# Opening loads of a gated cross-attention and expert kernel put in another order, with Pool's fills split in two

## The chip, the cores and the metric

One core of a Trainium2 chip runs the whole kernel. The metric is the device time of one execution in microseconds, the median over several executions.

## The reference, cut to what matters

The inputs are x (4 sequences of 512 rows of 256 numbers) and a context (4 sequences of 1601 rows of 192 numbers). The layer is gated cross-attention with 16 heads of 16 numbers, then a mixture of 8 routed experts and a shared one.

```
def _L0_xattn_ref(x, y, Wq, bq, Wk, bk, Wv, bv, W1, b1, W2, b2):
    q = (x @ Wq + bq).reshape(B, N, NUM_HEADS, HEAD_DIM)
    k = (y @ Wk + bk).reshape(B, M, NUM_HEADS, HEAD_DIM)
    v = (y @ Wv + bv).reshape(B, M, NUM_HEADS, HEAD_DIM)
    scores = jnp.einsum('bnhd,bmhd->bhnm', q, k) * scale
    attn = jax.nn.softmax(scores, axis=-1)
    out = jnp.einsum('bhnm,bmhd->bnhd', attn, v).reshape(B, N, IMAGE_DIM)
    h = jax.nn.relu(out @ W1 + b1)
    return h @ W2 + b2
...
x = x + jnp.tanh(g_xattn[0]) * _L0_xattn_ref(_layernorm(x, axis=-1), ctx_768, ...)
x = x + jnp.tanh(g_ffn[0]) * _L0_ffn_ref(_layernorm(x, axis=-1), ...)
return x
```

## The kernel before, in words

The kernel has two stages. `attention` goes through 16 units, one for each of the 4 sequences and each group of 4 heads, and `experts` does the mixture of experts after it. The change touches only the opening of `attention`, which prepares the first sequence.

Five instruction streams are written out by hand and meet at semaphores. `schedule()` gives the order of the work of TensorE, VectorE and ScalarE: a list `first`, a list `early`, then steps of the main loop. `first` begins with K0 (the job "K" of dt 0, block 0: Wk times the first 402 context columns), the two transposes XT of the normalised x, K1 (block 1), Q0 (Wq times x) and more key blocks. ScalarE takes each block out of PSUM with its bias, rounded, into `parts`; VectorE then makes the rest, the part that rounding lost (L984 for queries, L991 for keys).

From `parts`, SP assembles by DMA the operands of the scores, a key stack `kst[i]` and a query stack `qst[i]`. There are three pairs of stacks, NKB = 3, used in turn by the units. Each pair must have been filled by Pool first, with 1.0 and 0.0, since the loads write only three rows in four. The first stack is moved in three steps in `load_first_stacks` (L441, L445, L449): half of the keys after K1, the queries after Q0, the rest of the keys after block 3. TensorE's first score matmul (L826) waits for the first two. VectorE takes the maxima of the score tiles (L952), and only when those of a unit are known do the exponentials begin.

The opening before the change, stream by stream:

- SP (L428 to L433): front columns of the context in two loads, x of sequence 0, then the rest of the context; then it waits for `pool_ready` 3 and for K1, and moves the first stacks. After them come x of sequence 1 (L417), the second stacks and the row of maxima.
- ACT's DMA queue: Wk in three pieces, bk, Wq and bq (L600), counted on one semaphore `qk_loaded` (6 loads); then twelve loads (L612), Wv in three pieces, bv, W1, W2, b1, b2, two gates, Wr and rb, on `w_loaded`. After the twelve issues ScalarE loads its table (L614).
- Pool: small constants, the ones column of `vp` (L503), all three pairs of stacks (L505, L506), `pool_ready` 3; then the reciprocal root of the variance of x in two instructions (L289 veps, L291 rstd).
- VectorE: statistics of x (L906, L909), a wait for all of `qk_loaded`, then, once rstd is there, the normalisation of x into `xn` (L930).
- TensorE: waits for `pool_ready` 2 (the identity matrix) and all of `qk_loaded`, then goes through `first` and `early`. Keys of blocks 0 and 1 wait for `ctx_begun` (two loads), the others for `ctx_loaded`; the first value job waits for `w_loaded`.

Of the kernel before, what the change touches and what calls it, by code (L numbers as in the profile page):

```python
# [22 lines left out]
F32 = mybir.dt.float32  # L23
# [4 lines left out]
P = 128  # L28
B, N, D = 4, 512, 256
M, C = 1601, 192  # L30
H, HD = 16, 16
# [6 lines left out]
NT = N // P  # L38
# [25 lines left out]
NKB = 3  # L64
# [8 lines left out]
VW = HD + 1  # L73
# [220 lines left out]
def attention(nc, I, x1, stats, mv, veps, power, rstd, tg, ident, rows_dram,  # L294
              parts, cold, c0_lo, shared, halves):
    xn2, xn2T, wgu_s, wd_s, wr, rb, logit = shared
# [11 lines left out]
    for u, mt, _, jobs in steps:  # L308
        m = MT * u + mt
# [23 lines left out]
    with ExitStack() as ctx:  # L333
# [3 lines left out]
        def sem(name):  # L337
            return ctx.enter_context(nc.semaphore(name))
# [7 lines left out]
        gates = sb("gates", [P, 2])  # L346
        wq = halves.wq
        wk0_lo, wv0_lo, wk1_lo, wv1_lo = (halves.w_rest[:, i * D:(i + 1) * D] for i in range(4))
        wk0, wv0, wk1, wv1 = (halves.w_kv[:, i * D:(i + 1) * D] for i in range(4))
        bq, bk, b1 = sb("bq", [P, 2]), sb("bk", [P, 2]), sb("b1", [P, F1 // P])  # L350
        b2 = sb("b2", [P, D])
# [27 lines left out]
        x_loaded, w_loaded = [sem(f"x_loaded{b}") for b in range(B)], sem("w_loaded")  # L379
        qk_loaded = sem("qk_loaded")  # L380
        ctx_loaded = sem("ctx_loaded")
# [23 lines left out]

        QK_LOADS, W_LOADS = 6, 12
        STACK_LOADS, ROW_LOADS = 16 * 6, 16
# [7 lines left out]
        def _(sp):  # L415
            def load_x(b):
                sp.dma_start(x1[:, b * NT:(b + 1) * NT, :],  # L417
                             I["x"][b].rearrange("(t p) d -> p t d", p=P)).then_inc(x_loaded[b], 16)
# [7 lines left out]

            cut = KCUT[2]
            sp.dma_start(c0[:, 0:cut], I["ctxT"][0, 0:P, 0:cut]).then_inc(ctx_begun, 16)  # L428
            sp.dma_start(c1[0:C - P, 0:cut], I["ctxT"][0, P:C, 0:cut]).then_inc(ctx_begun, 16)
            load_x(0)  # L430
            for dst, r0, r1 in ((c0, 0, P), (c1, P, C)):
# [33 lines left out]
            def load_rows(u):  # L465
                sp.wait_ge(free_dve, freed["MX", u])
                sp.dma_start(qst[u % NKB][ROWS - 1:P:ROWS].rearrange("j p n -> j (p n)").bitcast(F32),
                             mneg[:].bitcast(F32)).then_inc(row_loaded[u % NKB], 16)

            sp.wait_ge(pool_ready, 3)  # L470
            load_first_stacks()
            load_x(1)
            load_stacks(1)
# [23 lines left out]
        def _(pool):  # L497
# [4 lines left out]
                                    pattern=[[-1, P]], channel_multiplier=1).then_inc(pool_ready, 1)  # L502
            nc.gpsimd.memset(vp[:, :, :, :, HD:VW].rearrange("p c m h o -> p (c m h) o"), 1.0)  # L503
            for i in range(NKB):
                nc.gpsimd.memset(kst[i][:].bitcast(F32), 1.0)  # L505
                last = nc.gpsimd.memset(qst[i][:].bitcast(F32), 0.0)  # L506
            last.then_inc(pool_ready, 1)
            first_at, second_at = (1, 2, 3, 5), (4, 6, 7)

            def make_rstd(b):  # L510
                rstd_on_pool(nc, pool, slice(b * NT, (b + 1) * NT), mv, veps, rstd, power, var_ready, first_at[b],
                             rstd_ready, 2 * b)
# [26 lines left out]

            make_rstd(0)  # L540
            pool.wait_ge(tanh_done, 1)
            pool.wait_ge(w_loaded, 16 * W_LOADS)
# [52 lines left out]
        def _(act):  # L595
            for dst, src in ((wk0[:], I["Wk"][0:P, :]), (wk1[0:C - P, :], I["Wk"][P:C, :]),
                             (wk1[C - P:P, :], I["Wk"][P:C, :]), (bk[:], I["bk"]),
                             (wq[:], I["Wq"].rearrange("(k p) n -> p k n", p=P)),
                             (bq[:], I["bq"])):
                act.dma_start(dst, src).then_inc(qk_loaded, 16)  # L600
            act.wait_ge(pool_ready, 1)
            for dst, src in ((wv0[:], I["Wv"][0:P, :]), (wv1[0:C - P, :], I["Wv"][P:C, :]),
                             (wv1[C - P:P, :], I["Wv"][P:C, :]), (bv[:], I["bv"]),
                             (w1[:], I["W1"].rearrange("(k p) n -> p k n", p=P)),
                             (w2[:], I["W2"].rearrange("(k p) n -> p k n", p=P)),
                             (b1[:], I["b1"]),
                             (b2[:], I["b2"].partition_broadcast(P)),
                             (gates[:, 0:1], I["g_xattn"].partition_broadcast(P)),
                             (gates[:, 1:2], I["g_ffn"].partition_broadcast(P)),
                             (wr[:], I["WrT"].rearrange("(k p) e -> p k e", p=P)),  # L610
                             (rb[:], I["rb"].partition_broadcast(P))):
                act.dma_start(dst, src).then_inc(w_loaded, 16)  # L612
            act.wait_ge(qk_loaded, 16 * QK_LOADS)
            nc.scalar.activation(warm[:], power[:], ACT.Identity)  # L614

            def take_pv(u):
# [82 lines left out]
        def _(pe):  # L699
# [29 lines left out]
            def do(job):  # L729
# [8 lines left out]
                elif kind == "Q":  # L738
                    _, b, dt = job
                    pe.wait_ge(free_act, freed["XT", b, 1])  # L740
                    for k in range(2):
# [117 lines left out]
            pe.wait_ge(padded, 1)  # L859
            pe.wait_ge(qk_loaded, 16 * QK_LOADS)  # L860
            for item in first + early:
# [29 lines left out]
        def _(dve):  # L891
# [32 lines left out]
            first_statistics()  # L924
            dve.wait_ge(qk_loaded, 16 * QK_LOADS)

# [652 lines left out]
```

## Time and profile before

| what | value |
|---|---|
| median of 3 executions | 1067.67 us (1067.33 to 1072.71) |
| the profiled execution | 1069.49 us |
| its span in the profile | 1067.70 us |
| TensorE matmul busy | 1024.8 us, 96% of the span |
| VectorE busy | 678.3 us, 64% |
| ScalarE busy | 604.6 us, 57% |
| Pool busy | 204.1 us, 19% |

The span runs from the first to the last instruction of the profiled execution; its own time of 1069.49 us has some 1.8 us around that. A matmul row counts as busy while its operands stream, so a busy TensorE need not be at its peak. In a timeline each row is a run of like instructions: start in us, length in us, engine, line, operation, what is written and read, how many, and in brackets the idle time of the engine before it and what ended that.

### The profile page before, as it was taken

Reading aid. Unit: us, or ns where it says so; the run is one execution under the profiler, and the core shown is the slowest. Engines: PE = TensorE matmul, PEld = TensorE weight load, DVE = VectorE, ACT = ScalarE, POOL = GpSimd, SP = SyncE. Lnnn points to the kernel's source line nnn. Section 1 sums busy time; section 2 is a strip of 40 time slices with the busy share of each in tenths; the row PEclk is TensorE's granted clock in tenths of the full one; section 3 lists DMA queues with packets and bytes.
Section 4 is the critical chain, followed back from the end, with each engine's and each line's share of the span. In section 5 each row is a group of like instructions: output and inputs, shape, how many; then the busy total and the mean of one; then the engine's idle time right before and its main releaser. Section 6 shows DMA issues by size and latency. Waiting matters only on the chain. (4 is left out here: it accounts for less than half of the span.)

```text
span 1067.7 us, 15608 instructions
## 1 busy us (share of the span) xinstructions
PE 1024.8 (96%) x5729; PEld 548.0 (51%) x5729; DVE 678.3 (64%) x923; ACT 604.6 (57%) x1120; POOL 204.1 (19%) x212
## 2 busy tenths in 40 slices
PE   5889999999999999999999999998899999999997
PEld 2443444433544434444533353333565888888874
DVE  3989786896677798578788678521487322233326
ACT  2137777777677777577788667774326222322221
POOL 5017500007200003600000030020002234333310
PEclk9989999999999999999999999999999999999999
DMA  6450230430203313203033020110680011111107
GB/s 168 114 140 27 59 63 1 123 63 1 62 2 62 82 43 62 43 21 62 1 62 62 1 62 1 60 60 1 204 289 25 26 50 56 51 54 50 51 25 241
DMA packets 38282, 70.15 MB, mean 66 GB/s; under 512 B 6849, under 2 KB 23361, under 8 KB 38209
## 3 DMA queue, kind: packets, MB, share of 16 engines
q1 hardware_dynamic: 30832, 56.42, 20.4%
q0 software_dynamic: 3744, 10.23, 3.1%
q10 hardware_dynamic: 3632, 2.51, 0.9%
q8 instruction: 48, 0.79, 0.3%
q14 instruction: 26, 0.20, 0.1%
HBM read 33.70 MB, written 9.31 MB: 40 GB/s over the span
## 5 line engine op out<-in xcount | busy, mean ns | idle before, releaser
L679 ACT ACTIVATE probs<-ring_ps 128x512 f32<-128x512 f32 (+1 forms) x832 | 443.1, 597 | 138.2 <-PE ring_ps L839 133.3
L952 DVE TENSOR_REDUCE mpart<-s_ps 128x2 f32<-128x1024 f32 x384 | 458.0, 1221 | 85.8 <-PE s_ps L826 85.8
L839 PE MATMUL ring_ps<-qst,kst 64*128 64x512 f32 (+1 forms) x832 | 233.3, 465 | 3.9 <-ACT probs L679 3.3
L854 PE MATMUL pv_ps<-probs,vp 128*32 128x512 f32 (+2 forms) x1664 | 222.3, 607 | 0.7 <-ACT probs L679 0.7
L839 PEld LDWEIGHTS ring_ps<-qst,kst 64*128 64x128 f32 (+1 forms) x832 | 100.8, 181 | 218.3 <-ACT probs L679 111.1
L826 PE MATMUL s_ps<-kst,qst 63*128 63x512 f32 (+1 forms) x1024 | 182.4, 400 | 8.4 <-DVE mpart L952 7.0
L826 PEld LDWEIGHTS s_ps<-kst,qst 63*128 63x128 f32 x1024 | 92.2, 186 | 69.5 <-DVE mpart L952 43.6
L1163 ACT ACTIVATE h_sb<-gu_ps 128x512 f32<-128x512 f32 x55 | 32.8, 597 | 150.7 <-PE gu_ps L1288 150.7
L1458 DVE TENSOR_TENSOR h_sb<-h_sb,gu_ps 128x512 f32<-128x512 f32 x55 | 37.8, 687 | 119.3 <-ACT h_sb L1163 119.2
L289 POOL TENSOR_SCALAR veps<-mv 128x4 f32<-128x4 f32 x8 | 1.9, 231 | 535.9 <-DVE mv L921 285.7
L1308 PE MATMUL y_ps<-wd,hT 128*128 x312 | 73.8, 379 | 0.0
L1154 POOL DMA_INDIRECT picked<-ysb,target x39 | 38.5, 987 | 131.9 <-DVE ysb L1490 131.9
L854 PEld LDWEIGHTS pv_ps<-probs,vp 128*32 128x32 f32 (+2 forms) x1664 | 32.5, 107 | 59.4 <-issue 45.2
L1288 PE MATMUL gu_ps<-wgu_lo,xb_hi 128*128 x156 | 61.2, 392 | 0.0
L1288 PE MATMUL gu_ps<-cold,parts 128*128 128x512 f32 x128 | 59.3, 609 | 1.1 <-PEq L333 1.1
L1308 PEld LDWEIGHTS y_ps<-wd,hT 128*128 128x128 f32 x312 | 56.2, 190 | 6.0
L1141 POOL DMA_INDIRECT xb<-rows,token x39 | 40.9, 1050 | 69.5 <-DVE token L1439 48.5
L1169 ACT ACTIVATE xb_hi<-t_ps 128x256 fp32r<-128x256 f32 x39 | 14.9, 383 | 51.3 <-PE t_ps L1260 51.3
L1288 PEld LDWEIGHTS gu_ps<-cold,parts 128*128 128x128 f32 x128 | 24.6, 195 | 26.6 <-issue 26.0
L1490 DVE COPY ysb<-y_ps 128x256 f32<-128x256 f32 x39 | 16.6, 425 | 33.1 <-PE y_ps L1308 33.1
L651 ACT ACTIVATE vp<-ring_ps 128x512 f32<-128x512 f32 (+1 forms) x28 | 15.9, 567 | 34.2 <-PE ring_ps L716 34.2
L1297 PEld LDWEIGHTS ht_ps<-ident,h_sb 128*128 128x128 f32 x220 | 27.4, 140 | 13.1 <-issue 7.4
(196 smaller groups left out, 1135.9 us busy)
## 6 DMA issues: line engine op xcount, KB each, us to landing
kst<-parts SPq DMA_DIRECT2D x45, 401.0 KB, 5.5
qst<-parts SPq DMA_DIRECT2D x48, 128.0 KB, 4.5
wgu<-in_WgT SPq DMA_DIRECT2D x16, 256.0 KB, 7.9
wgu<-in_WuT SPq DMA_DIRECT2D x16, 256.0 KB, 7.9
wd<-in_WdT SPq DMA_DIRECT2D x8, 512.0 KB, 9.7
wgu<-picked SPq DMA_DIRECT2D x8, 512.0 KB, 7.3
cold<-in_ctxT SPq DMA_DIRECT2D x3, 800.5 KB, 4.1
cold<-in_ctxT SPq DMA_DIRECT2D x6, 400.2 KB, 6.0
```

The source lines that it names most:

```text
L679: nc.scalar.activation(probs[0:w, m % NPB, h, :], ring_ps[0:w, bank(("st", idx)), :], ACT.Exp, scale=SCALE).then_inc(exp_done, 1)
L826: last = nc.tensor.matmul(out, qst[u % NKB][rows, p, i * P:(i + 1) * P], kst[u % NKB][rows, p, keys], start=True, stop=True)
L839: nc.tensor.matmul(ring_ps[0:w, bank(("st", idx)), :], kst[u % NKB][rows, h // 2, mt * P:mt * P + w], qst[u % NKB][rows, h // 2, :], start ...
L854: last = nc.tensor.matmul(pv_ps[32 * h:32 * h + c1 - c0, :], values[:, c0:c1], probs[0:w, m % NPB, h, :], start=(mt == 0), stop=(mt == MT ...
L952: nc.vector.tensor_reduce(mpart[:, :, p, t, q], s_ps[:, n % NSP], AX.X, ALU.max).then_inc(s_free, 1)
L1141: pool.indirect_dma_start(xb[:, r % NXB, :], None, rows_dram[:], bass.IndirectOffsetOnAxis(ap=token[:, r:r + 1], axis=0)).then_inc(xb_load ...
L1154: pool.indirect_dma_start(picked_dram[:], bass.IndirectOffsetOnAxis(ap=target[:, r:r + 1], axis=0), ysb[:, r % NXB, :], None).then_inc(y_s ...
L1163: nc.scalar.activation(h_sb[:, i % 2, :], gu_ps[:, i % 2, 0, :], ACT.Silu).then_inc(silu_done, 1)
L1288: last = nc.tensor.matmul(gu_ps[:, i % 2, f, :], x, w, start=(n == 0), stop=(n == len(products) - 1))
L1297: last = nc.tensor.transpose(ht_ps[:, i % 2, k * P:(k + 1) * P], h_sb[:, i % 2, k * P:(k + 1) * P], ident[:])
L1308: last = nc.tensor.matmul(y_ps[:, 0:D], hT[:, i % 2, k, :], w, start=(k == 0), stop=(k == FK - 1))
L1458: nc.vector.tensor_tensor(h_sb[:, i % 2, :], h_sb[:, i % 2, :], gu_ps[:, i % 2, 1, :], ALU.mult).then_inc(h_ready, 1)
```

## The change

The loads of the opening are put in another order and partly on another queue. x of sequence 0 is first on SP's queue, ahead of the context. bk and bq are first on ACT's queue, then Wk; these five count on a new semaphore `wk_loaded`, and Wq alone on `qk_loaded`. TensorE and VectorE wait for `wk_loaded` where they waited for `qk_loaded`, and the query jobs of sequence 0 wait for `qk_loaded`. The twelve other loads go from ACT's queue to SP's, behind the rest of the context and ahead of the first stacks, with W1 and W2 last. ScalarE's first small activation, which brings its table in, no longer waits for the loads. Pool fills one pair of stacks at the start; the other two pairs and `vp` are filled after rstd, once all four row tiles of x are normalised (`xn_ready`). A fourth count of `pool_ready` tells that, and SP waits for it ahead of x of sequence 1 and the second stacks.

```diff
--- before.py
+++ after.py
@@ -377,7 +377,7 @@
         gb2 = sb("gb2", [P, D])
 
         x_loaded, w_loaded = [sem(f"x_loaded{b}") for b in range(B)], sem("w_loaded")
-        qk_loaded = sem("qk_loaded")
+        wk_loaded, qk_loaded = sem("wk_loaded"), sem("qk_loaded")
         ctx_loaded = sem("ctx_loaded")
         ctx_begun = sem("ctx_begun")
         half_loaded = sem("half_loaded")
@@ -403,7 +403,7 @@
         gated = sem("gated")
         rows_stored = sem("rows_stored")
 
-        QK_LOADS, W_LOADS = 6, 12
+        WK_LOADS, QK_LOADS, W_LOADS = 5, 1, 12
         STACK_LOADS, ROW_LOADS = 16 * 6, 16
         def stacks(u):
 
@@ -425,9 +425,9 @@
                     sp.dma_start(dst[:, M:MP], I["ctxT"][b, r0:r1, 2 * M - MP:M]).then_inc(ctx_loaded, 16)
 
             cut = KCUT[2]
+            load_x(0)
             sp.dma_start(c0[:, 0:cut], I["ctxT"][0, 0:P, 0:cut]).then_inc(ctx_begun, 16)
             sp.dma_start(c1[0:C - P, 0:cut], I["ctxT"][0, P:C, 0:cut]).then_inc(ctx_begun, 16)
-            load_x(0)
             for dst, r0, r1 in ((c0, 0, P), (c1, P, C)):
                 sp.dma_start(dst[0:r1 - r0, cut:M], I["ctxT"][0, r0:r1, cut:M]).then_inc(ctx_loaded, 16)
                 sp.dma_start(dst[0:r1 - r0, M:MP], I["ctxT"][0, r0:r1, 2 * M - MP:M]).then_inc(ctx_loaded, 16)
@@ -467,8 +467,21 @@
                 sp.dma_start(qst[u % NKB][ROWS - 1:P:ROWS].rearrange("j p n -> j (p n)").bitcast(F32),
                              mneg[:].bitcast(F32)).then_inc(row_loaded[u % NKB], 16)
 
+            for dst, src in ((wv0[:], I["Wv"][0:P, :]), (wv1[0:C - P, :], I["Wv"][P:C, :]),
+                             (wv1[C - P:P, :], I["Wv"][P:C, :]), (bv[:], I["bv"]),
+                             (gates[:, 0:1], I["g_xattn"].partition_broadcast(P)),
+                             (gates[:, 1:2], I["g_ffn"].partition_broadcast(P)),
+                             (b2[:], I["b2"].partition_broadcast(P)),
+                             (b1[:], I["b1"]),
+                             (wr[:], I["WrT"].rearrange("(k p) e -> p k e", p=P)),
+                             (rb[:], I["rb"].partition_broadcast(P)),
+                             (w1[:], I["W1"].rearrange("(k p) n -> p k n", p=P)),
+                             (w2[:], I["W2"].rearrange("(k p) n -> p k n", p=P))):
+                sp.dma_start(dst, src).then_inc(w_loaded, 16)
+
             sp.wait_ge(pool_ready, 3)
             load_first_stacks()
+            sp.wait_ge(pool_ready, 4)
             load_x(1)
             load_stacks(1)
             load_rows(0)
@@ -500,11 +513,8 @@
             pool.wait_ge(pool_ready, 1)
             nc.gpsimd.affine_select(out=ident[:], in_=ident[:], compare_op=ALU.not_equal, fill=1.0, base=0,
                                     pattern=[[-1, P]], channel_multiplier=1).then_inc(pool_ready, 1)
-            nc.gpsimd.memset(vp[:, :, :, :, HD:VW].rearrange("p c m h o -> p (c m h) o"), 1.0)
-            for i in range(NKB):
-                nc.gpsimd.memset(kst[i][:].bitcast(F32), 1.0)
-                last = nc.gpsimd.memset(qst[i][:].bitcast(F32), 0.0)
-            last.then_inc(pool_ready, 1)
+            nc.gpsimd.memset(kst[0][:].bitcast(F32), 1.0)
+            nc.gpsimd.memset(qst[0][:].bitcast(F32), 0.0).then_inc(pool_ready, 1)
             first_at, second_at = (1, 2, 3, 5), (4, 6, 7)
 
             def make_rstd(b):
@@ -538,6 +548,12 @@
                                             ALU.subtract, ALU.mult).then_inc(xn2_ready, 1)
 
             make_rstd(0)
+            pool.wait_ge(xn_ready, NT)
+            for i in range(1, NKB):
+                nc.gpsimd.memset(kst[i][:].bitcast(F32), 1.0)
+                nc.gpsimd.memset(qst[i][:].bitcast(F32), 0.0)
+            nc.gpsimd.memset(vp[:, :, :, :, HD:VW].rearrange("p c m h o -> p (c m h) o"), 1.0
+                             ).then_inc(pool_ready, 1)
             pool.wait_ge(tanh_done, 1)
             pool.wait_ge(w_loaded, 16 * W_LOADS)
             nc.gpsimd.tensor_scalar(gb2[:], b2[:], tg[:, 0:1], None, ALU.mult).then_inc(gated, 1)
@@ -593,25 +609,13 @@
 
         @block.scalar
         def _(act):
-            for dst, src in ((wk0[:], I["Wk"][0:P, :]), (wk1[0:C - P, :], I["Wk"][P:C, :]),
-                             (wk1[C - P:P, :], I["Wk"][P:C, :]), (bk[:], I["bk"]),
-                             (wq[:], I["Wq"].rearrange("(k p) n -> p k n", p=P)),
-                             (bq[:], I["bq"])):
-                act.dma_start(dst, src).then_inc(qk_loaded, 16)
+            for dst, src in ((bk[:], I["bk"]), (bq[:], I["bq"]), (wk0[:], I["Wk"][0:P, :]),
+                             (wk1[0:C - P, :], I["Wk"][P:C, :]), (wk1[C - P:P, :], I["Wk"][P:C, :])):
+                act.dma_start(dst, src).then_inc(wk_loaded, 16)
+            act.dma_start(wq[:], I["Wq"].rearrange("(k p) n -> p k n", p=P)).then_inc(qk_loaded, 16)
             act.wait_ge(pool_ready, 1)
-            for dst, src in ((wv0[:], I["Wv"][0:P, :]), (wv1[0:C - P, :], I["Wv"][P:C, :]),
-                             (wv1[C - P:P, :], I["Wv"][P:C, :]), (bv[:], I["bv"]),
-                             (w1[:], I["W1"].rearrange("(k p) n -> p k n", p=P)),
-                             (w2[:], I["W2"].rearrange("(k p) n -> p k n", p=P)),
-                             (b1[:], I["b1"]),
-                             (b2[:], I["b2"].partition_broadcast(P)),
-                             (gates[:, 0:1], I["g_xattn"].partition_broadcast(P)),
-                             (gates[:, 1:2], I["g_ffn"].partition_broadcast(P)),
-                             (wr[:], I["WrT"].rearrange("(k p) e -> p k e", p=P)),
-                             (rb[:], I["rb"].partition_broadcast(P))):
-                act.dma_start(dst, src).then_inc(w_loaded, 16)
-            act.wait_ge(qk_loaded, 16 * QK_LOADS)
             nc.scalar.activation(warm[:], power[:], ACT.Identity)
+            act.wait_ge(wk_loaded, 16 * WK_LOADS)
 
             def take_pv(u):
                 act.wait_ge(pv_done, MT * (u + 1))
@@ -737,6 +741,8 @@
                         last = nc.tensor.transpose(slot[:, t * P:(t + 1) * P], xn[:, t, dt * P:(dt + 1) * P], ident[:])
                 elif kind == "Q":
                     _, b, dt = job
+                    if b == 0:
+                        pe.wait_ge(qk_loaded, 16 * QK_LOADS)
                     pe.wait_ge(free_act, freed["XT", b, 1])
                     for k in range(2):
                         last = nc.tensor.matmul(slot, wq[:, k, dt * P:(dt + 1) * P], xnT[:, k, :],
@@ -857,7 +863,7 @@
 
             pe.wait_ge(pool_ready, 2)
             pe.wait_ge(padded, 1)
-            pe.wait_ge(qk_loaded, 16 * QK_LOADS)
+            pe.wait_ge(wk_loaded, 16 * WK_LOADS)
             for item in first + early:
                 if item[0] == "S":
                     score(item)
@@ -922,7 +928,7 @@
                     last.then_inc(var_ready, 1)
 
             first_statistics()
-            dve.wait_ge(qk_loaded, 16 * QK_LOADS)
+            dve.wait_ge(wk_loaded, 16 * WK_LOADS)
 
             def normalise():
                 dve.wait_ge(rstd_ready, 2)
```

## Rows read from the trace of the kernel before

**Rows 1.** Windows: busy us of PE, PEld, DVE, ACT, POOL; then granted clock, DMA share, GB/s.

```profile
0.00:12.00 12.00, 0.02 (x1) 0.05 (x1) 3.67 (x10) 0.00 (x0) 11.16 (x13) 1.00 0.88 232
13.00:14.00 1.00, 1.00 (x2) 0.45 (x2) 0.00 (x0) 0.79 (x2) 0.92 (x3) 1.00 1.07 353
40.00:60.00 20.00, 17.29 (x82) 9.76 (x83) 19.73 (x19) 2.39 (x4) 0.00 (x0) 1.00 0.01 1
100.00:140.00 40.00, 39.97 (x247) 16.78 (x245) 31.84 (x34) 30.92 (x58) 20.52 (x20) 1.00 0.20 42
```

**Rows 2.** Timeline of TensorE, 11 to 30 us: start, us, instruction, idle before.

```profile
11.98 3.02 PE L757 MATMUL ring_ps<-cold,w_kv 128*128 128x402 f32 x4 [11.98 <-DMA bq<-in_bq]
16.05 1.97 PE L737 MATMUL ring_ps<-ident,xn 128*128 128x128 f32 x8 [1.05 <-DVE xn L930]
17.81 2.39 PE L757 MATMUL ring_ps<-cold,w_kv 128*128 128x402 f32 x4
20.04 1.88 PE L742 MATMUL ring_ps<-xnT,wq 128*128 128x512 f32 x4
21.75 5.55 PE L757 MATMUL ring_ps<-cold,w_kv 128*128 128x400 f32 x16
28.62 0.73 PE L826 MATMUL s_ps<-kst,qst 63*128 63x512 f32 x4 [1.32 <-DMA qst<-parts]
```

**Rows 3.** DMA issues, 0 to 16 us: KB each, us from issue to landing.

```profile
w<-in_W ACTq DMA_DIRECT2D x2, 512.0 KB, 7.7
x<-in_x SPq DMA_DIRECT2D x1, 512.0 KB, 7.4
cold<-in_ctxT SPq DMA_DIRECT2D x1, 402.0 KB, 4.1
...
cold<-in_ctxT SPq DMA_DIRECT2D x1, 201.0 KB, 4.7
...
w_kv<-in_Wk ACTq DMA_DIRECT2D x2, 64.0 KB, 4.3
...
bq<-in_bq ACTq DMA_DIRECT2D x1, 1.0 KB, 8.2
```

**Rows 4.** Timeline of Pool, 0 to 70 us.

```profile
1.53 0.82 POOL L503 MEMSET vp<- 128x416 f32 x1
2.20 2.82 POOL L505 MEMSET kst<- 128x3208 f32 x1
4.97 0.94 POOL L506 MEMSET qst<- 128x1024 f32 x1
...
13.12 0.25 POOL L289 TENSOR_SCALAR veps<-mv 128x4 f32<-128x4 f32 x1
```

**Rows 5.** Timeline of VectorE, 0 to 22 us.

```profile
9.32 1.41 DVE L906 BATCH_NORM_STATS2 stats<-x 128x6 f32<-128x256 f32 x4 [6.15 <-DMA x<-in_x]
10.76 0.38 DVE L909 BATCH_NORM_AGGREGATE mv<-stats 128x2 f32<-128x6 f32 x4
14.61 1.38 DVE L930 TENSOR_SCALAR xn<-x,mv,rstd 128x256 f32<-128x256 f32 x4 [3.47 <-POOL rstd L291]
```

**Rows 6.** Timeline of SP's queue, 0 to 34 us: issues of DMAs.

```profile
0.79 0.39 SPq L428 DMA_DIRECT2D cold<-in_ctxT  x1
...
1.86 0.82 SPq L417 DMA_DIRECT2D x<-in_x  x1
...
4.30 0.60 SPq L433 DMA_DIRECT2D cold<-in_ctxT  x1
21.66 1.90 SPq L441 DMA_DIRECT2D kst<-parts  x3
...
28.51 0.97 SPq L417 DMA_DIRECT2D x<-in_x  x1
```

**Rows 7.** Timeline of ACT, 0 to 14 us: first and last of twelve moved loads.

```profile
4.10 1.96 ACTq L612 DMA_DIRECT2D w_kv<-in_Wv  x3
...
10.52 1.74 ACTq L612 DMA_DIRECT2D rb<-in_rb  x1
```

## The prediction

> **What bounds the kernel now.** I first read the busy time by stretch [rows 1]. From 100 to 140 us TensorE is busy for 39.97 of 40 us: the long middle is bound by TensorE, and a change to the opening can move it in time but not shorten it. From 40 to 60 us VectorE is busy for 19.73 of 20 us, on the maxima of the first score tiles. From 0 to 12 us TensorE does nothing, while the DMA engines are 88% busy and Pool fills for 11.16 us. So only what lies ahead of the first score matmul can be gained, and it is gained once.
>
> Second, TensorE in order of time [rows 2]. It starts at 11.98 us, released by the landing of bq, the last of the six loads behind the one semaphore qk_loaded. It makes the first key block (K0) in 3.02 us, stands for 1.05 us until VectorE has normalised x, turns x (XT), makes the second key block (K1) and the first query block (Q0). The first score matmul comes at 28.62 us, released by the landing of the query stack. After it VectorE sets the pace, and nothing there waits for a load from HBM: the row of 40 to 60 us shows no DMA traffic. I therefore take the first score as the hinge: what it gains, the end gains.
>
> Third, what comes before these starts. The landings [rows 3]: x landed 7.4 us after its issue, the front columns of the context (402 and 201 KB) after 4.1 and 4.7 us. Pool [rows 4] fills vp and then three pairs of kst and qst, one pair of which stands there, and reaches veps only at 13.12 us. VectorE [rows 5] had the variances at 10.76 + 0.38 = 11.14 us, so x waited some 2 us for Pool. SP [rows 6] ends its opening loads at 4.30 + 0.60 = 4.90 us and issues the first key stack at 21.66 us, as soon as K1 is split; the first score follows 6.96 us later.
>
> **The change, part by part.** *TensorE's start.* The biases are now first on ACT's queue, and K0 waits for them, Wk and the context's front, no longer for Wq. At 0.65 us an issue (1.96 us for three [rows 7]) the fifth load of ACT's queue goes out at 0.79 + 4 x 0.65 = 3.4 us; with the 4.3 us that two of the Wk pieces took to land [rows 3] that makes 7.7 us, so the context is the later of the two. The context's front is now third on SP's queue, behind x. Upper end: the third of the same three loads landed at 1.86 + 7.4 = 9.3 us [rows 3, 6]. Lower end: the second piece of the front landed at 1.23 + 4.7 = 5.9 us when x was not ahead of it (its issue stands right behind the 0.79 + 0.39 us of the first piece), and x adds 512 KB, which at the 353 GB/s of 13 to 14 us [rows 1] is 1.5 us: 7.4 us. The same bytes cross the same queue, so the upper end is the nearer row; I take 9.0 us and, with the 0.1 us from x's landing at 9.26 to its first reader at 9.32 us [rows 5], a start at 9.1 us. K0 ends at 12.1 us.
>
> *Normalisation.* x is first in SP's queue, issued at 0.79 us. Landing: 4.1 us x 512/402 = 5.2 us after issue as the lower end, the old 7.4 us as the upper one: 6.0 to 8.2 us. I take 6.2 us, for a load in first place is what the 402 KB row was. Statistics take 1.82 us (9.32 to 11.14 us [rows 5]). Pool by then is idle: without vp it starts the one pair at 1.5 us, and 2.82 + 0.94 us [rows 4] end near 5.3 us. From veps to xn is 1.49 us (13.12 to 14.61 us), and xn takes 1.38 us [rows 4, 5]. The rows are ready at 6.2 + 0.1 + 1.82 + 0.1 + 1.49 + 1.38 = 11.1 us, 1.0 us under the end of K0. So the pause of 1.05 us goes, and XT starts at 12.15 us in place of 16.05 us: **-3.9 us**. If x takes the full 8.2 us, XT starts at 13.15 us, -2.9 us.
>
> *TensorE's clock.* Over the opening the granted clock reads 1.00 although the durations show two levels: K0's four matmuls of 402 columns take 3.02 us, the sixteen of 400 columns from 21.75 us on 5.55 us, 0.35 us each [rows 2]. The first is the 1.2 GHz level, the second 2.4 GHz. K1 has both, 2.39 us for four. The engine had rested for 1.05 us before XT, and the higher level came in K1. Without that rest it may come earlier relative to the work: at best XT (16.05 to 17.81 us) takes 0.9 us in place of 1.8 and K1 (17.81 to 20.04 us) 1.4 in place of 2.2, -1.7 us; at worst nothing, 0 us. I take **-1.0 us**, because K0, XT and K1 now make one unbroken run. The Trainium skill (TensorE: Matmul & The Clock Gate, section on the HAM clock gate) says that the slow clock is the default and that sustained matmul activity releases it. By that rule the term would be near -1.7 us and the whole change near -5.6 us; the rows of K0 and K1 agree that the start is slow, and no row yet shows an unbroken start.
>
> *Queues.* SP now issues 12 more loads before its first stack. On ACT's queue these took from 4.10 to 12.26 us, 8.2 us, 1.74 us of it on the last [rows 7]. SP would be through at 4.90 + 8.2 = 13.1 us, and it needs to be free at 21.66 - 4.9 = 16.8 us: cover 3.7 us, cost 0. W1 and W2 (1 MB) go out last, near 11.9 and 12.5 us; ahead of them everything else was issued by then, so at 353 GB/s they are down by some 16 us, before the first stack moves. If they take the 7.7 us from issue to landing of before [rows 3], they hold the queue until 20.2 us, and the stacks behind them start late: 0 to +2.3 us, taken as 0 because the queue ahead of them has drained. Their readers, the values, come some 20 us later. ACT is free for its table load 8 us sooner, which nothing waited for. Wq, last of ACT's six, has at the worst the 8.2 us of bq [rows 3] from 4.1 us on, 12.3 us; Q0 needs it near 15 us, for it started at 20.04 us [rows 2]: 0.
>
> *Pool's second fill.* Two pairs and vp are 2 x 3.76 + 0.82 = 8.3 us [rows 4], from 11.1 to 19.4 us. SP waits for it before the load of x(1), the second stacks and the row of maxima behind that; it gets there at 28.51 - 4.9 = 23.6 us [rows 6], cover 4.2 us: 0. That VectorE slows Pool or is slowed is bounded by the statistics at 9.32 us, which ran beside a fill at 0.35 us each.
>
> **Sum.** -3.9 - 1.0 = **-4.9 us**. The profiled execution took 1069.49 us around a span of 1067.70 us, 1.8 us above the median of the runs, 1067.67 us. It would go to 1064.6 us; the median to **1062.8 us**, -0.46%. A measurement of this kernel tells about 0.5%, 5.3 us, from no change.
>
> **The rivals.** (a) *Context early and clock early.* The front lands at its lower end, K0 ends at 10.6 us, xn at 11.1 us sets XT (-4.9 us), and the clock gives -1.6 us: -6.5 us, 1061.2 us. For it: the biases are tiny, and x now shares the engines with them instead of with Wk. Against: the DMA engines were already 88% busy from 0 to 12 us, so order moves bytes but adds none. It is also what the skill's rule on the clock would lead to. (b) *A transfer in the way.* x or W2 is late as bounded above: -4.9 + 2.3 = -2.6 us, or -2.9 us and no clock gain: near 1065 us. (c) *SP's issuing becomes the bound, and the kernel is slower.* If each of the 12 moved loads took the 1.74 us of ACT's last one, because the queue is full, SP would be at 4.90 + 20.9 = 25.8 us when the first stack is due, against 21.66 us before: +4.1 us, 1071.8 us. It decides from a mean of (21.66 - 4.90) / 12 = 1.40 us an issue on; SP's own seven opening loads took 4.1 us together, 0.59 us each, which is against it. (d) *The change does not do what it says*: the DMA engines share their time so that context and x land together at the old 11.8 us whatever the order: 0 us, 1067.7 us. Against it, the first load landed at 4.9 us.
>
> **How the numbers follow.** Forecast 0.47, its own range -3.9 us (no help from the clock) to -5.6 us; (a) 0.32; (b) 0.12; (c) 0.04; (d) 0.05. Faster by over 0.5% is (a) and the upper edge of the forecast, 0.40; within 0.5% is the rest of the forecast, (b) and (d), 0.56; slower is (c), 0.04. The range takes in forecast and (a) with its unknown ends, and (b): 1060.0 to 1065.8 us. It leaves out (c) and (d) and the far edge of (a).
>
> **What would show it.** Right: the first matmul near 9.1 us, released by the context and not by bq; XT right behind K0 with no pause; Pool's veps right behind the variances, near 8 us; the first key stack issued near 16.8 us and the first score near 23.7 us; from there each row of the middle some 4.9 us earlier. Wrong: a first matmul after 10 us, XT waiting for xn, SP busy with W1 or W2 when K1 is split, the first score more than 7 us behind the stack's issue, or a shift at the first score that is not found again at 100 us.

## The result, and the profile after

The changed kernel took 1067.47 us, the median of 22 runs (1063.77 to 1071.86), the kernel before 1071.53 us, the median of 22 (1067.33 to 1080.36). The ratio of their runs is put at 0.9956, 95% interval 0.9941 to 0.9971: 4.7 us, 0.44%, less. The medians themselves lie 4.06 us apart. That is near the -4.9 us of the forecast in size and sign, and yet the measured time lies outside the stated range, because before's median of 22 runs stands 3.9 us above that of the three runs shown ahead of the prediction. The profiled execution of the changed kernel took 1071.86 us, the longest of its runs, so its span says nothing of the gain.

The timeline of TensorE in the changed kernel, 5 to 30 us (start, us, instruction, idle time before and what ended it), answers to [rows 2]:

```profile
9.36 3.02 PE L763 MATMUL ring_ps<-cold,w_kv 128*128 128x402 f32 x4 [9.36 <-DMA w_kv<-in_Wk]
12.18 1.29 PE L741 MATMUL ring_ps<-ident,xn 128*128 128x128 f32 x8
13.88 1.62 PE L763 MATMUL ring_ps<-cold,w_kv 128*128 128x402 f32 x4 [0.41 <-DVE parts L997]
...
17.05 5.55 PE L763 MATMUL ring_ps<-cold,w_kv 128*128 128x400 f32 x16
23.97 0.73 PE L832 MATMUL s_ps<-kst,qst 63*128 63x512 f32 x4 [1.37 <-DMA qst<-parts]
```

The first matmul comes 2.62 us sooner, XT follows K0 without a pause, and the first score comes at 23.97 in place of 28.62 us: -4.65 us. Two things are new. K0 is released by Wk, no longer by a bias. And K1 now waits 0.41 us for VectorE to take the rest of K0, the part that rounding lost, out of its bank (the three PSUM banks of these jobs are used in turn, and XT has the other two).

What was issued and when it landed (KB each, us from issue to landing), against [rows 3]:

```profile
...
x<-in_x SPq DMA_DIRECT2D x1, 512.0 KB, 3.9
...
cold<-in_ctxT SPq DMA_DIRECT2D x1, 201.0 KB, 5.4
...
w_kv<-in_Wk ACTq DMA_DIRECT2D x2, 64.0 KB, 5.9
...
bq<-in_bq ACTq DMA_DIRECT2D x1, 1.0 KB, 4.8
```

The timelines of Pool and VectorE, against [rows 4, 5]:

```profile
4.24 0.95 POOL L517 MEMSET qst<- 128x1024 f32 x1
6.64 0.25 POOL L289 TENSOR_SCALAR veps<-mv 128x4 f32<-128x4 f32 x1 [1.46 <-DVE mv L915]
...
10.59 2.77 POOL L553 MEMSET kst<- 128x3208 f32 x1 [2.56 <-DVE xn L936]
...
17.80 0.83 POOL L555 MEMSET vp<- 128x416 f32 x1
```

```profile
4.72 1.41 DVE L912 BATCH_NORM_STATS2 stats<-x 128x6 f32<-128x256 f32 x4 [1.55 <-DMA x<-in_x]
6.16 0.38 DVE L915 BATCH_NORM_AGGREGATE mv<-stats 128x2 f32<-128x6 f32 x4
9.14 1.38 DVE L936 TENSOR_SCALAR xn<-x,mv,rstd 128x256 f32<-128x256 f32 x4 [2.60 <-DMA w_kv<-in_Wk]
```

Pool has its first pair filled at 5.19 us and waits for the variances, not they for Pool. The normalisation begins at 9.14 us, and its row names Wk as what it waited for: VectorE stands in its program at the wait for the five loads, with rstd there since 8.02 us. SP's queue, against [rows 6]:

```profile
0.79 0.45 SPq L417 DMA_DIRECT2D x<-in_x  x1
...
10.31 0.95 SPq L480 DMA_DIRECT2D w<-in_W  x2
16.96 1.90 SPq L441 DMA_DIRECT2D kst<-parts  x3
...
23.87 0.99 SPq L417 DMA_DIRECT2D x<-in_x  x1
```

It is through with all its loads at 10.31 + 0.95 = 11.26 us, issues the first stack at 16.96 us, and finds Pool's second fill done (17.80 + 0.83 = 18.63 us) when it needs it at 23.87 us.

From there on the question is what TensorE's clock does. The granted clock is 1.00 at the 2.4 GHz level and 0.50 at the 1.2 GHz level; for a whole run it is the mean. Windows of the changed kernel, TensorE alone (length, busy us, granted clock, DMA share, GB/s):

```profile
33.00:36.50 3.50, 2.05 (x10) 1.00 0.58 113
36.60:39.90 3.30, 3.30 (x11) 0.50 0.03 7
64.00:67.30 3.30, 2.18 (x10) 1.00 0.98 305
67.40:74.10 6.70, 6.37 (x27) 0.50 1.07 263
674.00:691.90 17.90, 16.09 (x99) 1.00 0.27 89
692.00:698.70 6.70, 6.24 (x25) 0.50 0.00 0
729.50:736.30 6.80, 4.44 (x29) 1.00 0.00 0
736.40:743.10 6.70, 4.96 (x12) 0.50 0.00 0
...
797.80:801.20 3.40, 3.40 (x32) 1.00 0.00 0
```

Six times the clock falls to 0.50: in the four stretches shown, from 801.3 to 804.6 us, and once more from some 828.2 us on. Five of the six follow a stretch in which TensorE was busy for only part of the time: 2.05 of 3.50 us before 36.6 us, 2.18 of 3.30 before 67.4, 16.09 of 17.90 before 692, 4.44 of 6.80 before 736.4, 1.46 of 3.40 before 828. The sixth does not: ahead of 801.3 us TensorE reads as busy for 3.40 of 3.40 us, with matmuls of 40 columns. In the profiled run of before the clock falls only twice, from 70.8 to 77.5 us and at that same work at 801.3 us; the stretches at 36.6, 692 and 736 us were at 1.00:

```profile
36.60:39.90 3.30, 2.38 (x11) 1.00 0.97 200
692.00:698.70 6.70, 5.62 (x35) 1.00 0.02 8
736.40:743.10 6.70, 4.07 (x18) 1.00 0.00 0
801.30:804.60 3.30, 3.30 (x6) 0.50 0.00 0
```

Followed along the run, the changed kernel is 4.66 us ahead at VectorE's first maximum (24.53 against 29.19 us), 3.47 us at Pool's gb row behind the first low stretch (62.89 against 66.36 us), 3.5 us at 100 us (maxima at 97.04 against 100.56 us), and 0.87 us behind at the first gated product of the experts (761.60 against 760.73 us), after the two stretches at 692 and 736 us. So these two profiles differ by their clock more than by the change.

### The profile page after: what moved, and what is told of

It is laid out like the page before. It is cut to its first block and busy times, and to the rows that moved or that the text cites. A ratio compares the mean times of both kernels' runs of the same rounds, so it can differ in the third digit from the quotient of the medians.

```text
span 1070.1 us, 15609 instructions
## 1 busy us (share of the span) xinstructions
PE 1030.8 (96%) x5729; PEld 551.1 (51%) x5729; DVE 678.2 (63%) x923; ACT 604.5 (56%) x1120; POOL 204.2 (19%) x212
## 3 DMA queue, kind: packets, MB, share of 16 engines
q10 hardware_dynamic: 1392, 1.05, 0.4%
## 5 line engine op out<-in xcount | busy, mean ns | idle before, releaser
L860 PE MATMUL pv_ps<-probs,vp 128*32 128x512 f32 (+1 forms) x1664 | 223.6, 610 | 0.7 <-ACT probs L683 0.7
L1294 PE MATMUL gu_ps<-gate_hi,xb_hi 128*128 x78 | 34.1, 437 | 0.2 <-DVE h_sb L1464 0.2
```

What stands on the lines that cost most here:

```text
L860: last = nc.tensor.matmul(pv_ps[32 * h:32 * h + c1 - c0, :], values[:, c0:c1], probs[0:w, m % NPB, h, :], start=(mt == 0), stop=(mt == MT ...
L1294: last = nc.tensor.matmul(gu_ps[:, i % 2, f, :], x, w, start=(n == 0), stop=(n == len(products) - 1))
```

## Experiments

The first score of one and the same opening repeats to about 0.4 us from profile to profile (23.97, 24.21 and 24.37 us in three profiles of the changed opening), while whole times spread over 8 us; a single load can vary more, Wq by a microsecond from issue to landing. So the parts of the change are read from the start of the first score, which stood at 28.62 us before and at 23.97 us after, and times are compared only where a kernel has many runs.

**The two halves alone.** First the load order and waits, with Pool filling everything first:

```diff
...
-            nc.gpsimd.memset(kst[0][:].bitcast(F32), 1.0)
-            nc.gpsimd.memset(qst[0][:].bitcast(F32), 0.0).then_inc(pool_ready, 1)
+            nc.gpsimd.memset(vp[:, :, :, :, HD:VW].rearrange("p c m h o -> p (c m h) o"), 1.0)
+            for i in range(NKB):
+                nc.gpsimd.memset(kst[i][:].bitcast(F32), 1.0)
+                last = nc.gpsimd.memset(qst[i][:].bitcast(F32), 0.0)
+            last.then_inc(pool_ready, 1)
...
```

> The changed load order and waits, but Pool fills all three pairs of stacks and vp first, as before. Theory (both halves are needed, since Pool ends its fills near 13.1 us): first matmul near 9.4 us as in the changed kernel, but xn starts only near 14.6 us, XT near 16.0 us behind a pause of some 3.6 us, and the first score comes at 28.3 to 28.9 us: nearly nothing of the 4.65 us is left. Rival (the load order alone carries the gain): first score before 26 us.

Its TensorE:

```profile
9.59 3.02 PE L759 MATMUL ring_ps<-cold,w_kv 128*128 128x402 f32 x4 [9.59 <-DMA w_kv<-in_Wk]
16.05 1.97 PE L737 MATMUL ring_ps<-ident,xn 128*128 128x128 f32 x8 [3.45 <-DVE xn L932]
...
29.15 0.73 PE L828 MATMUL s_ps<-kst,qst 63*128 63x512 f32 x4 [1.16 <-DMA qst<-parts]
```

Nothing is left: K0 is early, but XT stands for 3.45 us behind Pool, and the first score is 0.5 us later than before the change: behind a rest of 3.45 us, in place of 1.05, the higher clock came later (K1 took 2.89 us, against 2.39). Then Pool's split alone, in the kernel before:

```diff
...
-            for i in range(NKB):
-                nc.gpsimd.memset(kst[i][:].bitcast(F32), 1.0)
...
+            nc.gpsimd.memset(kst[0][:].bitcast(F32), 1.0)
...
+            pool.wait_ge(xn_ready, NT)
+            for i in range(1, NKB):
+                nc.gpsimd.memset(kst[i][:].bitcast(F32), 1.0)
...
```

> Pool's split alone, with the old loads and waits. Theory: x lands at 9.3 us, the first matmul waits for bq until 12.0 us, VectorE waits for the same loads, and xn is ready near 13.4 us, before K0 ends at 15.0 us; so only the pause of 1.05 us goes, with what the unbroken run gives back of the clock: first score between 26.0 and 27.6 us. Rival (Pool's fill was what held the opening): first score before 25 us.

```profile
11.99 3.02 PE L761 MATMUL ring_ps<-cold,w_kv 128*128 128x402 f32 x4 [11.99 <-DMA bq<-in_bq]
14.80 1.91 PE L741 MATMUL ring_ps<-ident,xn 128*128 128x128 f32 x8
...
26.80 0.74 PE L830 MATMUL s_ps<-kst,qst 63*128 63x512 f32 x4 [1.38 <-DMA qst<-parts]
```

-1.8 us, as expected: the pause goes, the start stays. The halves alone give +0.5 and -1.8 us, together -4.65 us; each opens what the other leaves shut.

**The waits and places of single loads.** K0, and VectorE ahead of the normalisation, waiting for Wq as well:

```diff
...
-        WK_LOADS, QK_LOADS, W_LOADS = 5, 1, 12
+        WK_LOADS, W_LOADS = 6, 12
...
-            act.dma_start(wq[:], I["Wq"].rearrange("(k p) n -> p k n", p=P)).then_inc(qk_loaded, 16)
+            act.dma_start(wq[:], I["Wq"].rearrange("(k p) n -> p k n", p=P)).then_inc(wk_loaded, 16)
...
```

> The changed kernel, but K0 waits for Wq too, as before. Wq landed at 3.53 + 7.5 = 11.0 us in the changed kernel. Theory (the split of the wait is worth what lies between Wk's landing at 9.3 us and Wq's): first matmul near 11.2 us, first score near 25.5 us, 1.5 us later than 23.97 us. Rival (another load would hold K0 anyway): first score within 0.4 us of 23.97 us.

```profile
12.08 3.02 PE L761 MATMUL ring_ps<-cold,w_kv 128*128 128x402 f32 x4 [12.08 <-DMA wq<-in_Wq]
...
27.21 0.73 PE L830 MATMUL s_ps<-kst,qst 63*128 63x512 f32 x4 [1.36 <-DMA qst<-parts]
```

The theory held in kind, but the price is 3.2 us and not 1.5. About 1 us of it is that Wq, issued at the same time, landed near 12 us here and at 11.0 us in the changed kernel's profile; the rest is the wait itself, and 0.5 us behind K0's start. So the separate wait for Wq is worth some 2 to 3 us, about half of the gain or more. Next, Wk ahead of the biases:

```diff
-            for dst, src in ((bk[:], I["bk"]), (bq[:], I["bq"]), (wk0[:], I["Wk"][0:P, :]),
-                             (wk1[0:C - P, :], I["Wk"][P:C, :]), (wk1[C - P:P, :], I["Wk"][P:C, :])):
+            for dst, src in ((wk0[:], I["Wk"][0:P, :]), (wk1[0:C - P, :], I["Wk"][P:C, :]),
+                             (wk1[C - P:P, :], I["Wk"][P:C, :]), (bk[:], I["bk"]), (bq[:], I["bq"])):
```

> The changed kernel with Wk's three pieces ahead of the two biases on ACT's queue. In the changed kernel K0 was released by Wk (9.36 us), not by the context, which was down near 7.3 us. Theory (the biases in front hold Wk back by their issues, 1.0 us, and little more): Wk lands near 7 us, but then the last bias holds the same semaphore; K0 starts at 8.3 to 9.0 us and the first score comes 0.4 to 1.0 us sooner, 23.0 to 23.6 us. Rival (a bias behind Wk is as late as bq was in the kernel before, 11.8 us, so biases in front are what makes the early start): K0 after 10.5 us and the first score after 25 us.

```profile
10.35 3.02 PE L763 MATMUL ring_ps<-cold,w_kv 128*128 128x402 f32 x4 [10.35 <-DMA bq<-in_bq]
...
24.96 0.73 PE L832 MATMUL s_ps<-kst,qst 63*128 63x512 f32 x4 [1.38 <-DMA qst<-parts]
```

My theory fell. Two loads of 1 KB behind Wk hold K0 until 10.35 us; bq took 6.8 us from issue to landing, against 4.8 us in front of it. The rival had the size nearer, if not quite (10.35 us for after 10.5, 24.96 us for over 25). Biases in front are worth 1.0 us in this profile. Then the context ahead of x:

```diff
-            load_x(0)
             sp.dma_start(c0[:, 0:cut], I["ctxT"][0, 0:P, 0:cut]).then_inc(ctx_begun, 16)
             sp.dma_start(c1[0:C - P, 0:cut], I["ctxT"][0, P:C, 0:cut]).then_inc(ctx_begun, 16)
+            load_x(0)
```

> The changed kernel with the context's front ahead of x on SP's queue, the old order of these three. Theory (with Wk as the last condition of K0 the context is not what counts, and x has 1 to 2 us to spare behind K0): context down near 6 us, x near 8 us, K0 still near 9.3 us, xn ready near 13 us in place of 10.5, XT about 0.8 us later; first score 24.2 to 25.2 us. Rival (x's place is worth as much as the biases'): first score after 26 us.

VectorE's statistics and TensorE:

```profile
12.15 1.41 DVE L912 BATCH_NORM_STATS2 stats<-x 128x6 f32<-128x256 f32 x4 [8.99 <-DMA x<-in_x]
```

```profile
9.93 3.02 PE L763 MATMUL ring_ps<-cold,w_kv 128*128 128x402 f32 x4 [9.93 <-DMA w_kv<-in_Wk]
17.00 1.97 PE L741 MATMUL ring_ps<-ident,xn 128*128 128x128 f32 x8 [4.05 <-DVE xn L936]
...
30.13 0.73 PE L832 MATMUL s_ps<-kst,qst 63*128 63x512 f32 x4 [1.40 <-DMA qst<-parts]
```

This fell too, and by the largest amount; the rival's sign, a first score after 26 us, came. x, third on the queue, landed 10.3 us after its issue, XT stood for 4.05 us, and the first score is later than in the kernel before. Without x in front nothing of the gain is left. I had x at 8 us by the old order's 7.4 us; why it is later by 3 us than in the kernel before, in the same place of the same queue, no run here separates. Last, the twelve loads back on ACT's queue:

```diff
...
-                sp.dma_start(dst, src).then_inc(w_loaded, 16)
...
+                act.dma_start(dst, src).then_inc(w_loaded, 16)
...
```

> The changed kernel with the twelve loads of Wv, W1, W2 and the rest back on ACT's queue, behind Wq. Theory (all queues share the DMA engines, and these loads now compete with x, the context and Wk): x and Wk land 0.5 to 1.5 us later, first score 24.3 to 25.5 us, and ScalarE, which issues them, is ready in time. Rival (the queue does not matter, the order in front does): first score within 0.3 us of 23.97 us.

```profile
9.45 3.02 PE L762 MATMUL ring_ps<-cold,w_kv 128*128 128x402 f32 x4 [9.45 <-DMA w_kv<-in_Wk]
...
24.24 0.73 PE L831 MATMUL s_ps<-kst,qst 63*128 63x512 f32 x4 [1.36 <-DMA qst<-parts]
```

0.27 us, inside what the opening varies by and under the 0.3 us of the rival: for the first score the queue of these loads makes no difference that this profile shows. The Trainium skill (DMA: Bandwidth & Descriptors, Issuing engines are not separate DMA queues) says that loads issued by different engines run in the end on the same 16 DMA engines; the 0.27 us of this run agrees.

**The clock in the opening.** Identity matmuls ahead of K0:

```diff
             pe.wait_ge(pool_ready, 2)
+            for _ in range(32):
+                nc.tensor.matmul(s_ps[:, 0, 0, 0:P], ident[:], ident[:], start=True, stop=True)
```

> The changed kernel with 32 matmuls of the identity with itself, 128 columns each, ahead of K0, into a score bank that nothing reads before it is written anew; they fill TensorE's rest from 1.7 us on. Theory (K0 and XT run at the lower clock only because the engine comes from rest): the higher level is reached before 9.4 us, K0 takes 1.5 us in place of 3.02, the first score comes 1.2 to 1.7 us sooner, 22.3 to 22.8 us. Rival (the level rises at a set time, near 12.7 us, whatever was done before): K0 still 3.0 us and the first score within 0.3 us of 23.97 us.

```profile
1.62 9.39 PE L866 MATMUL s_ps<-ident 128*128 128x128 f32 x64 [1.62 <-POOL ident L514]
10.85 1.52 PE L763 MATMUL ring_ps<-cold,w_kv 128*128 128x402 f32 x4
...
23.94 0.73 PE L832 MATMUL s_ps<-kst,qst 63*128 63x512 f32 x4 [1.36 <-DMA qst<-parts]
```

K0 takes 1.52 us in place of 3.02, and all of it before the 12.7 us of the rival: here the level follows from what TensorE did before, and the rival of a fixed moment is out. But the 32 ended after Wk had landed (K0 starts at 10.85 us, not 9.36), and what the clock gave was lost again: 23.94 us. With 24 of them:

> The changed kernel with 24 identity matmuls ahead of K0 in place of the 32 that ended after Wk had landed. Theory (only the level of the clock makes K0 long): the 24 end near 9.1 us, K0 starts at 9.4 us as in the changed kernel and takes 1.5 us, XT starts near 11.0 us, the first score comes at 22.3 to 22.8 us in place of 23.97 us, and the time is 1 to 2 us under the changed kernel of the same call at an equal granted clock. Rival (xn or the next wait, VectorE's rest of K0, holds XT or K1 where they were): first score after 23.5 us.

```profile
1.63 8.07 PE L866 MATMUL s_ps<-ident 128*128 128x128 f32 x48 [1.63 <-POOL ident L514]
9.53 1.52 PE L763 MATMUL ring_ps<-cold,w_kv 128*128 128x402 f32 x4
10.88 1.04 PE L741 MATMUL ring_ps<-ident,xn 128*128 128x128 f32 x8
...
22.64 0.73 PE L832 MATMUL s_ps<-kst,qst 63*128 63x512 f32 x4 [1.38 <-DMA qst<-parts]
```

The first score comes at 22.64 us, 1.33 us sooner than in the changed kernel. Times: 1066.85 us, median of 12 (1065.44 to 1070.91), 0.9967 of the kernel before (0.9951 to 0.9983). The 12 runs of the changed kernel beside it, reported below, have a median of 1068.66 us; the two overlap too much to tell these medians apart. At an equal clock they do differ: on the changed kernel's line, 1062 us + 612 us x (1 - granted clock), the 12 runs with the 24 matmuls all lie low, by 0.4 to 2.7 us, 1.2 us in the mean.

**The level and the spread.** The kernel before once more, to see its granted clocks run by run:

> The kernel before, unchanged, to see its runs one by one beside their granted clock. Theory (the level and the spread of both kernels come from stretches at the lower clock): over the 22 runs of the changed kernel the time follows 1061.97 us + 612.5 us x (1 - granted clock), with 0.56 us left over; the kernel before should follow the same slope within a third, on a line 4 to 5 us higher (near 1066.5 us at full clock), and its runs near 1072 us should be those at 0.99 and below. Rival (something else, loads or stores, makes the spread): no such line, runs at 0.995 that differ by over 3 us. Its first score stands at 28.6 us within 0.3 us.

Together with the runs of before that stood beside it these are 26 runs, 1067.85 to 1079.59 us, median 1072.12 us, with granted clocks from 0.996 down to 0.981. They follow 1065.4 us + 667 us x (1 - clock), with a scatter of 1.0 us around it. The slope is within a tenth of that of the changed kernel, and the line is 3.4 us higher at full clock: a little under the 4 to 5 us expected. The rival had no line; there is one. The changed kernel again, beside the last kernels:

> The changed kernel, unchanged, beside the others on one chip. Theory: 0.995 to 0.997 of the kernel before, runs on the line 1062 us + 612 us x (1 - granted clock) within 1 us, first score at 23.97 us within 0.3 us. Rival (the first comparison was chance): 0.998 or more, or a first score over 1 us elsewhere.

1068.66 us, median of 12 (1064.88 to 1075.52), 0.9980 of before (0.9961 to 0.9999), first score at 24.21 us. The first score is where the theory had it. The ratio is not: 0.998 is where the rival, that the first comparison was chance, began, and the interval takes in the expected 0.997 as well. One run, at a clock of 0.981, took 1075.52 us, 1.9 us off the line where 1 us was expected; the others keep to it. What speaks against chance is the comparison at an equal clock. Over all runs whose clock is listed, 55 of before and 34 of the changed kernel, the two lines at a common slope (683 us per unit of clock) lie 3.8 us apart (standard error 0.2).

Matmuls that nobody reads, put where TensorE rests, into banks that are free there (the lines with F1 columns in the first step stand three times; two waits for these banks, which the edit adds as well, are left out here):

```diff
...
+            def keep(out, n, moving):
+                for _ in range(n):
+                    nc.tensor.matmul(out, ident[:], moving, start=True, stop=True)
...
+                    keep(pv_ps[:, 0:P], 1 if n_scores <= 12 else 0, ident[:])
...
+            keep(pv_ps[:, 0:F1], 2, w1[:, 0, :])
...
+                if at == 0:
+                    keep(pv_ps[:, 0:F1], 1, w1[:, 0, :])
...
+                if u == UNITS - 1:
+                    keep(s_ps[:, 0, 0, 0:D], 1, w1[:, 0, 0:D])
...
+                if job[0] == "SUM" or (job[0] in ("OT", "W1", "W2") and job[2] == 0):
+                    keep(s_ps[:, 0, 0, 0:F1], 2, w1[:, 0, :])
...
```

> The changed kernel with matmuls that nobody reads in the stretches where TensorE rests and the lower clock was seen to follow: one of 128 columns after each of the first twelve scores, five of 512 columns from the last early score to the first exponentials (61 to 67 us), one of 256 columns in each step of the last unit and two of 512 ahead of its closing jobs. They write to banks that are free there; the output is the same. Theory (the level and the spread come from rests of TensorE that let the clock fall): the stretches at the lower clock near 67 and 737 us are gone or shorter, the granted clock of the runs is 0.994 or more, and the median falls by 2 to 5 us against the changed kernel of the same call, with a spread from lowest to highest run under 5 us in place of 8. Rival (the clock falls for reasons other than rest): same granted clocks, same spread, and the median the same or 1 to 3 us longer by the added matmuls.

Windows of the filled kernel, TensorE alone:

```profile
67.40:74.10 6.70, 6.25 (x21) 1.00 1.06 269
692.00:698.70 6.70, 6.70 (x37) 1.00 0.01 2
736.40:743.10 6.70, 6.35 (x30) 1.00 0.00 0
745.00:1060.00 315.00, 310.76 (x1433) 1.00 0.28 90
```

Half of the theory held: in the stretches that were at 0.50 the clock is now at 1.00, and the whole run is at 0.999. One profile would not show it, as the kernel before had some of these stretches at 1.00 without any fill. The runs do: the seven filled ones stand at 0.993 to 0.999 (median 0.994), the 12 of the changed kernel beside them at 0.981 to 0.995 (median 0.989). So rests of TensorE account for a good part of the low level; for all of it they are not shown to, as the fall at 801.3 us comes out of no rest that the rows show, and the clock still fell somewhere in the other filled runs. The other half fell: the time rose to 1076.91 us (median of 7, 1071.91 to 1078.10), 1.0064 of before (1.0042 to 1.0086). Its profiled span, 1070.1 us at a clock of 0.999, is as long as that of the changed kernel's profile, 1070.1 us at 0.984, and at an equal clock the filled runs lie 9 to 12 us above the changed kernel's line: the additions, matmuls and waits together, cost more than the clock gave. The rival, the same clocks and at most 3 us more, fell as well. Both additions together:

> Both sets of added matmuls together. Theory (they act in different places): first score at 22.3 to 22.8 us and the shorter low-clock stretches of the filled kernel; the median 3 to 7 us under the changed kernel of the same call, about 0.990 to 0.993 of the kernel before. Rival (what is gained in the opening is lost to another fall of the clock, since the work then stands elsewhere against it): median within 2 us of the changed kernel.

1073.39 us (median of 12), 1.0025 of before (1.0003 to 1.0047). The clock is at 0.992 to 0.998 (median 0.997), and the first score came at 22.59 us, but the fill took more than that away: the expected 0.990 to 0.993 fell, and so did the rival's 2 us, with 4.7 us between this median and the changed kernel's. The low level that is left in its profile comes once behind a stretch with rests (767.5 to 771 us, busy for 2.56 of 3.50 us) and once behind the matmuls of 40 columns again (801.5 to 804.9 us, busy for 3.40 of 3.40 us).

## Why the prediction was right or wrong

- **TensorE's start.** 9.36 us for 9.1 us, by two errors that cancel: the context landed at 1.82 + 5.4 = 7.2 us, under my lower end, and Wk later than my 7.7 us, since two of its pieces took 5.9 us and not the 4.3 us of [rows 3]. Named wrong: the releaser is Wk.
- **Normalisation.** x landed 3.9 us after its issue, at 4.7 us; I took 6.2 us and a lower end of 6.0 us. These 1.5 us bought nothing, because VectorE waits for Wk ahead of xn. Ready at 9.14 + 1.38 = 10.5 us, for 11.1 us. XT at 12.18 us, for 12.15 us; the pause of 1.05 us is gone as said, -3.87 us for -3.9 us.
- **The clock term.** From XT's start to the stack's issue it was 16.05 to 21.66 us, 5.61 us; now 12.18 to 16.96 us, 4.78 us. -0.8 us for -1.0 us, and inside the bounds 0 to -1.7 us; 0.4 us of it went to the wait for K0's bank, which I had not seen. That wait also caps the term: in all seven profiles without a pause or added matmuls ahead, K1 starts 4.51 or 4.52 us after K0, whether XT takes 1.29 or 1.92 us. So the 0.9 us that the best case gave to XT could not come. The rule of the Trainium skill that the prediction weighed (TensorE: Matmul & The Clock Gate, section on the HAM clock gate: the slow clock is the default, and sustained matmul activity releases it) agrees in kind with the run with 24 matmuls ahead of K0, 1.52 us for 3.02; the -1.7 us that the prediction drew from it did not come.
- **Queues and Pool's fill.** SP through at 11.3 us for 13.1 us, the second fill done at 18.6 us for 19.4 us, both hidden as said. Rivals (b), (c) and (d) did not come, and of (a) only the landing of the context, which gained nothing behind Wk; SP's twelve issues took 6.3 us (4.96 to 11.26 us), half a microsecond each.
- **The sum.** -4.65 us at the first score, for -4.9 us. At the end it is -4.7 us by the ratio of the runs, -4.06 us between the medians, and -3.8 us at an equal clock. So the first score is a fair hinge, but not to the last microsecond: the prediction wanted the whole shift again at 100 us, and the profiles show 3.5 us there, with the low stretch from 36.6 to 39.9 us in between. The sums that agree owe something to luck: two errors cancel in TensorE's start, and the step with x was missed by 1.5 us where it did not count.
- **The step that failed: "the median to 1062.8 us".** The sum was subtracted from 1067.67 us, the median of three runs, as if that were the kernel's level, and the range of 1060.0 to 1065.8 us held the uncertain terms of the change alone. The level was 1071.5 us, measured over 22 runs, and the three runs themselves lay 5.4 us apart. The prediction itself named 5.3 us as what a measurement of this kernel cannot tell from no change, and left that out of its range. What the runs showed in its place: both kernels spread over 8 us and more along a line of their granted clock, and the profiled run of before, at 0.995, was one of those at a high clock. With the ratio right, 1071.53 - 4.9 = 1066.6 us would have stood 0.8 us from the measured median.

Open stays why the same kernel falls to the low clock in one run and not in the next, and what sets where the stretches fall.

## What to carry to other kernels

Read an opening as a set of gates that open in turn, and price each part with the others in place: here two halves gave +0.5 and -1.8 us alone and -4.65 us together. A wait on a bundle of loads costs as much as its last one, and the last one may be 1 KB. Before a time is forecast, look at how far the runs of the same kernel lie apart and put that into the range; the change's own terms are the smaller part of it when the gain is half a per cent.

## What the runs showed of the hardware that I had not expected

- A kernel that keeps TensorE 96% busy still loses clock: the granted mean ran from 0.981 to 0.996 over 55 runs of the kernel before, and 0.01 of it is worth 6 to 7 us of 1070. A fall came after a stretch whose longest single pause was under 1 us (64 to 67.3 us, busy for 2.18 us, then 6.7 us at 0.50), and in nine of the fourteen profiles one came, within some 1 us of their end, behind the 32 matmuls of 40 columns in the experts stage, which read as busy without a gap.
- Two low stretches of 6.7 us each, between 674 and 760 us, took the changed kernel's profile from 3.6 us ahead (VectorE's maxima at 670.80 against 674.44 us) to 0.9 us behind, where the profile of before was at 1.00 throughout: some 2.2 us each, not the 3.4 us that half the rate would make of 6.7 us. A likely reason, not tested, is that TensorE is not busy all the time there at the full clock either (5.62 and 4.07 of 6.70 us in the run of before).
- bq, 1 KB, took 8.2 us to land behind Wk and Wq [rows 3], 6.8 us behind Wk, and 4.8 us ahead of both. The Trainium skill (DMA: Bandwidth & Descriptors, Queues, rings and completion order) says that a load's semaphore count lands only after every earlier write of the same DMA engine, across its queues; the order of the three numbers agrees, and no run here takes the rule apart from plain queueing.
